# Regrouped weight splits, row additions moved in GpSimd's order, and a cheaper e^x - 1 in a fused three-stage kernel

### What is the reference?

```python
h = s4d_tokens(log_dt, x, B, inv_A_real, A_imag)     # (16, 128, 1024): 2 Re sum_n C_n (e^{dtA} - 1)/A * e^{dtA l}
h = concatenate([h, txt], axis=1)                    # (16, 256, 1024)
h = h + attn(layernorm(h))                           # h @ Win.T, 4 mixer layers of width 128, h @ Wout.T + bout
h = h + ffn(layernorm(h))                            # 1024 x 1024 base + top-2 of 8 rank-16 experts

# one mixer layer
y = silu(layernorm(h) * l1w + l1b); h = h + sconv(y) * scl      # complex decaying scan along the sequence
y = layernorm(h) * l2w + l2b;       h = h + silu(y @ w1.T + b1) @ w2.T + b2
```

### Which lines change?

- **Expert weights.** Three pieces are split in each of the 8 steps (ScalarE high, GpSimd two low, VectorE one low behind its two last products of a step), where it was four pieces in six steps. The last load's pieces are finished behind the loop. Wout lies first in the packed weights now, so its two column sums and the bias sum are taken in other steps.
- **Mixer.** The transposes of the feed-forward half write the second half of bank 7. VectorE's first product of a step no longer waits for the second half's scaled transposes. TensorE's order of the feed-forward matmuls and of the scan's centering is changed, and most of the filler matmuls (`keep_clock`) are gone. Part of the rotation tables moves to the end of the filter stage and to VectorE.
- **Expert stage.** GpSimd's additions of a bias to a whole row come behind the gate of a slot. VectorE takes the level and the residual of tile 1 earlier. Tile 0 computes one more base chunk ahead of the transpose of its gated low-rank part.
- **Filter stage.** e^x comes from the decay table's column of power 1, and e^x - 1 = (e^x + 1) tanh(x/2) replaces a quotient with a reciprocal. A square moves to ScalarE.

```diff
-WF_BASE, WF_AG = 0, KC * VOC
-WF_OUT = WF_AG + KC * AG
-WF_B = WF_OUT + VOC
+WF_OUT, WF_BASE = 0, VOC
+WF_AG = WF_BASE + KC * VOC
+WF_B = WF_AG + KC * AG
...
-            issue(dve.tensor_scalar(S(OMT), S(T), -1.0, 1.0, ALU.mult, ALU.add))
+            dve.wait_ge(grown, 1)
+            issue(dve.scalar_tensor_tensor(S(EM1), E, 1.0, S(T), ALU.add, ALU.mult))
...
-            issue(dve.reciprocal(S(Q), S(OMT)))
...
-            issue(dve.scalar_tensor_tensor(S(EM1), S(T), 2.0, S(Q), ALU.mult, ALU.mult))
-            dve.tensor_scalar(center[:], ident[:], -1.0 / DIM, None, ALU.add).then_inc(center_made, 1)
-            settle(0)
-            issue(dve.tensor_scalar(S(E), S(EM1), 1.0, None, ALU.add))
...
-        weights_ps = [banks[:, 6 + k % 2].rearrange("p (c d) -> p c d", d=DIM) for k in range(1 + DEPTH)]
+        weights_ps = [banks[:, b].rearrange("p (c d) -> p c d", d=DIM) for b in (6, 7, 6, 5, 6)]
...
-                return banks[:, 1 if k else 2, 0:SEQ]
+                return banks[:, 7, SEQ:2 * SEQ] if k else banks[:, 2, 0:SEQ]
...
             def slot(t, p, after):
+                pool.wait_ge(low_made, made(t, 1))
+                row_bias(t)
+                if t == 0:
+                    biased_row(2)
                 if after > 0:
-                    row_part(t + 1)
+                    row_scale(t + 1)
+                if t == 0:
+                    biased_row(TILES - 1)
...
             pool.wait_ge(z_lo_made, 2)
-            biased_row(TILES - 1)
-            row_part(0)
+            for k in range(1, SPLITS):
+                split_low(PIECES - SPLITS + k)
+            biased_row(1)
+            row_scale(0)
             row_rstd(0, UNITS + 1)
             slots(pool, slot)
...
-                if i >= 2:
-                    split_low((i - 1) * GROUP - 1)
...
                 dve.wait_ge(y_made, one + 1)
-                if two is not None:
-                    dve.wait_ge(y2_made, two + 1)
                 dve.tensor_tensor(turned_y, ...)
...
+                if i > 0:
+                    split_low(i * SPLITS - 1)
+                if i == 1:
+                    dve.wait_ge(late_projected, 1)
+                    dve.wait_ge(late_rotations, 1)
+                    double_one(dve, step, rot, rotated_late, 1, SEQ // 4, SEQ)
...
             row_stats(0)
-            row_low(0, 0)
+            row_low(0, 0, [0])
+            row_level(1)
+            row_low(0, 0, [1])
+            residual(1)
             normalize(0, UNITS + 1)
-            row_level(1)
-            residual(1)
             row_stats(1)
             slots(dve, slot)
...
-                base(t, p, [2])
+                early = 3 if t > 0 else 4
+                base(t, p, range(2, early))
                 turn_low(t)
-                base(t, p, [3, 4, 5])
+                base(t, p, range(early, 6))
...
-                if i >= 2:
-                    keep_clock(4 if i == 2 else 8, 7)
                 if first_leads(i):
+                    if i > 2:
+                        keep_clock(4, 6)
                     turn_normal(0, one)
-                if two is not None:
+                    state_before_mix(one)
+                    if two is not None:
+                        turn_normal(1, two)
+                        state_before_back(two)
...
+                        hidden(two)
+                else:
                     turn_normal(1, two)
                     state_before_back(two)
...
+                    hidden(two, [0])
+                    turn_normal(0, one)
+                    hidden(two, range(1, FC))
+                    back(two)
+                    state_before_mix(one)
...
                 center_mix(one)
-                if two is not None and before < FC:
-                    back(two, range(before, FC))
+                if two is not None and first_leads(i):
+                    back(two)
```

More of the change, by code:

```diff
@@ L200, in tokens_and_projection @@
         g2 = sb(ctx, "g2", [P, TOK, BATCH])
-        small = sb(ctx, "small", [P, 20, TOK])
+        small = sb(ctx, "small", [P, 18, TOK])
         half = sb(ctx, "half", [P, DEPTH])
@@ L258, in tokens_and_projection @@
         mag_made = sem(ctx, "mag_made")
+        grown = sem(ctx, "grown")
         trig_made = sem(ctx, "trig_made")
@@ L289, in tokens_and_projection @@
         CONSTS = 8
+        ONE = NA + NB1 + 1
+        assert POWERS[ONE] == 1
         TURN_STEPS = 2
@@ L367, in tables @@
                 if q == 0:
-                    pool.wait_ge(mag_made, NJ)
+                    pool.wait_ge(grown, 1)
+                    pool.wait_ge(mag_made, NJ - 1)
                 else:
@@ L433, in _ @@
             row_rstd(0, slice(0, BATCH))
+            double(pool, step, rot, rotation_products, slice(EARLY_LAYERS, DEPTH), EARLY, SEQ // 8)
             row_rstd(1, slice(BATCH, BATCH + 1))
@@ L461, in _ @@
             S = lambda k: small[:, k]
-            X, THETA, K, R, RHO, DT, EAR, T, OMT, EM1, E, S2, ER_, EI, PAR2, AR2, A2, Q, AR, TA = range(20)
+            X, THETA, K, R, RHO, DT, EAR, T, EM1, S2, TA, ER_, EI, PAR2, AR2, A2, Q, AR = range(18)
+            E = mag[:, :, ONE]
             p_im, c_ab = par[:, 1], par[:, 2:4]
@@ L493, in _ @@
             dve.wait_ge(act_small, 3)
-            issue(dve.tensor_scalar(S(OMT), S(T), -1.0, 1.0, ALU.mult, ALU.add))
+            dve.wait_ge(grown, 1)
+            issue(dve.scalar_tensor_tensor(S(EM1), E, 1.0, S(T), ALU.add, ALU.mult))
             dve.wait_ge(turns_steps, 1)
             dve.tensor_scalar(whole_turns, turns[:], ROUND, None, ALU.add).then_inc(rounded, 1)
-            settle(0)
-            issue(dve.reciprocal(S(Q), S(OMT)))
+            dve.tensor_scalar(center[:], ident[:], -1.0 / DIM, None, ALU.add).then_inc(center_made, 1)
             part_of_turn(0)
-            settle(0)
-            issue(dve.scalar_tensor_tensor(S(EM1), S(T), 2.0, S(Q), ALU.mult, ALU.mult))
-            dve.tensor_scalar(center[:], ident[:], -1.0 / DIM, None, ALU.add).then_inc(center_made, 1)
-            settle(0)
-            issue(dve.tensor_scalar(S(E), S(EM1), 1.0, None, ALU.add))
             issue(dve.reciprocal(S(Q), S(A2)))
@@ L525, in _ @@
             issue(dve.tensor_tensor(hs_ps[:, 1], first_ps[:, 1], both[:, 0], ALU.add))
-            dve.wait_ge(act_small, 5)
-            mul(TA, S(S2), S(S2))
-            mul(EI, S(EI), S(E))
+            dve.wait_ge(act_small, 6)
+            mul(EI, S(EI), E)
+            mul(TA, S(TA), E)
             settle(1)
-            mul(TA, S(TA), S(E))
-            settle(0)
             issue(dve.tensor_tensor(both[:], wider(S(EI)), hs_ps, ALU.mult))
+            settle(1)
             issue(dve.scalar_tensor_tensor(S(ER_), S(TA), -2.0, S(EM1), ALU.mult, ALU.add))
@@ L543, in tables @@
                 if q == 0:
-                    dve.wait_ge(mag_made, NJ)
+                    dve.wait_ge(mag_made, NJ - 1)
                     dve.wait_ge(g_made, 2)
@@ L617, in _ @@
         def _(act):
-            X, THETA, K, R, RHO, DT, EAR, T, OMT, EM1, E, S2, ER_, EI = range(14)
+            X, THETA, K, R, RHO, DT, EAR, T, EM1, S2, TA, ER_, EI = range(13)
             act.wait_ge(consts, CONSTS)
@@ L625, in _ @@
             act.activation(small[:, T], small[:, X], ACT.Tanh, scale=0.5).then_inc(act_small, 1)
+            act.activation(mag[:, :, ONE], small[:, X], ACT.Exp).then_inc(grown, 1)
             for j, steps in enumerate(POWERS):
-                if steps > 0:
+                if steps > 0 and j != ONE:
                     act.activation(mag[:, :, j], small[:, X], ACT.Exp, scale=float(steps)).then_inc(mag_made, 1)
@@ L683, in _ @@
             act.wait_ge(dve_small, R_CLAMPED)
+            act.activation(small[:, S2], small[:, R], ACT.Sin, scale=0.5).then_inc(act_small, 1)
             act.activation(small[:, EI], small[:, R], ACT.Sin).then_inc(act_small, 1)
-            act.activation(small[:, S2], small[:, R], ACT.Sin, scale=0.5).then_inc(act_small, 1)
+            act.wait_ge(act_small, 4)
+            act.activation(small[:, TA], small[:, S2], ACT.Square).then_inc(act_small, 1)
             sines(0)
@@ L809, in layers_and_experts @@
         UNITS = DEPTH * BATCH
-        PIECES = LOADS * SPLITS
-        GROUP = 4
-        assert PIECES == GROUP * (UNITS - 2)
+        assert LOADS == UNITS
         squares = [buf(f"squares{n}", [P, CH, P]) for n in (1, 2)]
@@ L820, in layers_and_experts @@
         rotated = conv_im[:].rearrange("p (k m) -> p k m", k=2)
+        rotated_late = kT[:, KC:KC + 2]
         conv_re = buf("conv_re", [P, SEQ])
@@ L920, in layers_and_experts @@
         row_b_made = sem(ctx, "experts_row_b_made")
+        row_half_made = sem(ctx, "experts_row_half_made")
         y_done = sem(ctx, "experts_y_done")
@@ L954, in layers_and_experts @@
         block = ctx.enter_context(nc.Block())
-        LATE_NEEDED = [0, 4, 6, 7]
+        LATE_NEEDED = [0, 1, 3, 4]
         def halves(i):
@@ L978, in layers_and_experts @@
         GATE_STEPS = 9
```

(89 more changed lines are left out.)

1 line of the change is left out of this document (added).

### What does the profiler show before the change?

The page is one execution under the profiler, slowest core; times in us unless marked ns, Lnnn a source line. Parts: engine busy times, 40 slices in busy tenths (PEclk is TensorE's granted clock), DMA queues, the critical chain, the costliest instruction groups (busy, mean ns, idle before and its releaser), DMA issues. The chain is left out here.

```text
span 227.1 us, 3603 instructions; the slowest of 8 cores (224.6 to 227.1 us)
## 1 busy us (share of the span) xinstructions
PE 187.6 (83%) x1186; PEld 165.5 (73%) x1186; DVE 139.1 (61%) x322; ACT 122.2 (54%) x307; POOL 128.4 (57%) x211
## 2 busy tenths in 40 slices
PE   0055299989978869999999999927889999999994
PEld 0055199979977758799799788826778888888882
DVE  0999999898957724755856774716324634634402
ACT  3999477979553687879778787640203003003000
POOL 3858879999953457899999987441004004004000
PEclk9999569999999997999999999995999999999999
DMA  4895000000002860434270000000001101101102
GB/s 83 161 314 201 1 1 3 0 0 3 0 0 40 227 211 4 129 83 157 113 248 7 3 1 0 3 1 0 0 0 49 47 0 45 51 0 42 50 0 92
DMA packets 4385, 13.45 MB, mean 59 GB/s; under 512 B 912, under 2 KB 1296, under 8 KB 4112
## 3 DMA queue, kind: packets, MB, share of 16 engines
q1 hardware_dynamic: 4368, 13.24, 19.5%
HBM read 11.14 MB, written 2.10 MB: 58 GB/s over the span
## 5 line engine op out<-in xcount | busy, mean ns | idle before, releaser
L1575 PE MATMUL banks<-wf,x_hi 128*128 128x512 f32 x128 | 37.5, 410 | 0.0
L737 PE MATMUL k_ps<-xs,ys 128*128 128x128 f32 (+1 forms) x256 | 32.1, 287 | 5.1 <-POOL ys L382 4.3
L737 PEld LDWEIGHTS k_ps<-xs,ys 128*128 128x128 f32 x256 | 31.4, 204 | 5.9 <-issue 5.8
L1575 PEld LDWEIGHTS banks<-wf,x_hi 128*128 128x128 f32 x128 | 24.3, 196 | 5.5
L1045 POOL TENSOR_TENSOR row<-row,kT 128x1024 f32<-128x1024 f32 x4 | 9.5, 2385 | 26.9 <-ACT row L1405 26.9
L1575 PE MATMUL banks<-wf,x_lo 128*128 128x512 f32 x64 | 21.2, 403 | 0.0
L1535 PE MATMUL banks<-y2l,w 128*128 128x256 f32 x64 | 17.3, 418 | 0.7 <-ACT y2l L1353 0.4
L382 POOL TENSOR_TENSOR ys<-w_im,n 128x512 f32<-128x512 f32 x16 | 17.2, 1080 | 0.5
L1030 POOL TENSOR_TENSOR wf<-wf_raw,wf 128x472 fp32r<-128x472 f32 x14 | 17.2, 1253 | 0.5 <-POOL rot L108 0.5
L1362 ACT ACTIVATE s<-banks,b_sb 128x256 f32<-128x256 f32 x32 | 14.3, 474 | 5.6 <-PE banks L1535 5.5
L1025 POOL TENSOR_TENSOR l_rstd<-var,minus_half 128x2 f32<-128x2 f32 x18 | 12.6, 704 | 7.6 <-ACT squares L1331 7.6
(11 more groups left out here) (222 smaller groups left out, 460.4 us busy)
## 6 DMA issues: line engine op xcount, KB each, us to landing
wf_raw<-in_experts SPq DMA_DIRECT2D x6, 708.0 KB, 5.4
out<-row SPq DMA_DIRECT2D x8, 256.0 KB, 2.0
w_raw<-in_experts SPq DMA_DIRECT2D x2, 708.0 KB, 4.9
row<-in_txt SPq DMA_DIRECT2D x2, 512.0 KB, 8.0
w<-in_w_t SPq DMA_DIRECT2D x1, 1024.0 KB, 10.9
w_raw<-in_w_n SPq DMA_DIRECT2D x1, 1024.0 KB, 12.7
kT<-in_row_bias SPq DMA_DIRECT2D x2, 512.0 KB, 7.4
win_sb<-in_win_n SPq DMA_DIRECT2D x1, 512.0 KB, 5.3
```

Of the source, the lines that this page charges most:

```text
L737: mm = pe.matmul(to, y[:, r, part, h:h + 2].rearrange("p h b c -> p (h b c)"), x[:, r, h:h + heads].rearrange("p h b a -> p (h b a)"), sta ...
L1575: mm = pe.matmul(dst[:, half(h)], x, w, start=(start and k == 0), stop=(stop and k == 2))
```

### How fast was the old version?

| what | value |
|---|---|
| time, median of 3 runs | 229.54 us (229.1 to 231.08) |
| profiled execution: its own time, and its span | 228.87 us, 227.1 us |
| TensorE busy | 187.6 us, 83% of the span |
| VectorE, ScalarE, GpSimd busy | 139.1, 122.2, 128.4 us |
| granted TensorE clock, 0 to 20, 20 to 30, 30 to 40 us | 1.00, 0.63, 0.85 |
| granted TensorE clock, 80 to 90, 90 to 150 us | 0.83, 1.00 |
| granted TensorE clock, 150 to 160, 160 to 227 us | 0.66, 1.00 |

### What was expected?

TensorE was taken to set the end from about 150 us, the mixer before it being a chain through all engines. Gains of 7.0 + 3.0 + 1.0 = 11.0 us from 229.5 gave 218.5 us, range 213.5 to 223.5 us.

### Did it help?

New time over old: 1.0407, so slower.

| kernel | median | range | executions |
|---|---|---|---|
| before | 229.32 us | 227.91 to 231.08 | 4 |
| changed | 238.66 us | 238.35 to 239.13 | 4 |

The changed kernel is slower: ratio 1.0407, 95% interval 1.028 to 1.0534. The ratio and its interval count only the executions in which neither die ran behind the other. In all four, at least half of the cores ran a long stretch at a reduced granted clock: all eight in the profiled one (239.13 us, span 237.3 us) and four to six in the others. That is the subject of most of what follows.

A forecast was written before the change was run, and what follows sets the result against it.

The forecast's parts named there:

- a falling clock: Mixer: with most filler matmuls gone, 35 us of slowed matmuls cost 24 us, about 242 us; slower by over 1%: 0.03.
- The doubling on VectorE: Mixer step 1: it partly takes back perhaps 1 us gained by earlier centering and lighter ScalarE and GpSimd steps.
- The expert stage: Start of the expert stage: waits and slow clock go, 9.0 us, less 2.0 us taken off, a gain of 7.0 us.
- TensorE's wait for the level of tile 1: Expert stage start: taking the level first and moving a row addition behind the gate removes nearly all of 5.23 us.
- the half clock behind it (2.4 us): Expert stage, behind the 5.23 us pause: the next 15 matmuls took 5.90 us, should take 3.51; 2.4 us come back.
- the stop of 1.39 us ahead of the transpose of the gated part: Expert stage: one more base chunk covers this 1.39 us stop of TensorE.
- The 2.0 us taken off: Expert stage: deducted for GpSimd's two last low pieces and a row addition, for which tile 1's residual waits.
- The mixer: Mixer: scan's first product earlier in every second step, 2.5 us, plus perhaps 1 us, partly taken back: 3.0 us.
- The filter stage: Filter stage: VectorE loses a 0.94 us reciprocal and small operations; GpSimd is nearly as full, so 1.0 us gained.

The follow-up runs named there:

- the unaltered kernel: The changed kernel with nothing altered, timed again beside its variants: 234.74 us on chip 2, 224.9 us on chip 14.

### Why was the prediction wrong, point by point?

**The main cause: a granted clock of 0.81 of full speed that stayed to the end, 13.8 us.** The prediction said 218.5 us, and 238.66 us came. The changed kernel took 238.66 us where at least half of its cores, all eight in the profiled execution, fell to 0.81 of full clock at about 104 us, and 224.9 us on a chip where none did, while the kernel before took 229.3 and 229.6 us beside them. Within one execution on a third chip, two cores at 0.81 ended at 232.4 to 232.5 us and the six undisturbed ones at 221.5 to 222.5 us. The mixer and the expert stage, by VectorE's first and last product of the scan (L1298 before, L1313 after, L1315 with the doubling on GpSimd), on the slowest core of each profiled execution:

| | first | last | end | mixer | rest |
|---|---|---|---|---|---|
| before | 78.6 | 136.9 | 227.1 | 58.3 | 90.2 |
| changed, as first measured | 78.4 | 146.0 | 237.3 | 67.6 | 91.3 |
| changed, no core at 0.81 | 78.3 | 142.3 | 223.2 | 64.0 | 80.9 |
| and with the doubling on GpSimd | 78.4 | 136.0 | 216.9 | 57.6 | 80.9 |

The second and third lines are one program: 0.81 cost 3.6 us in the mixer and 10.4 us behind it, more than the whole gain of the expert stage.

The prediction had named a falling clock as the strongest way to the other side, but gave it a chance of 0.03 for slower, put it down to the missing filler matmuls, and priced it at the half clock for 35 us (242 us). The side and the size came out near, and that is luck, for the mechanism didn't: it was a third level, held for 130 us. In the sum itself no term stood for it. With the fillers (matmuls whose result nobody reads) put back the kernel took 225.2 and 225.9 us and without them 224.9 us. So where 0.81 stays away the fillers buy nothing: they kept off a second fall to the half clock, and took 2.0 us in the last four steps of the mixer.

What brings 0.81 is settled in part. The program has a share in it: on one chip the changed kernel had a pair of cores there in six of six executions, and the kernel before, on the same chip, in none of seven. Something outside the program has a share too: on another chip neither had it, in four and seven executions. That may be the chip or the time, as each chip was used at one time only. Which part of the change does it is open. What the three profiled executions with 0.81 have in common is that it began as TensorE came to a stop of 0.7 to 2 us between two steps of the mixer, behind a stretch of matmuls without a gap; the kernel without 0.81 had such stops too. Not sufficient by itself is TensorE's pause of 4.9 us at the start of mixer step 2, with the fall to half clock behind it and the common return: all were there, on all eight cores, in the run with the fillers put back (a pause of 4.0 us), and in the unaltered kernel on the chip without 0.81. With the doubling of layer 1's rotation back on GpSimd there is no such pause, and that variant was never at 0.81 in eight executions, but on chips where the unaltered kernel had none or wasn't run.

Of the 0.81 the Trainium skill says (TensorE: Matmul & The Clock Gate, section "Seeing it yourself") that a limiter of peak current takes a whole die to 13/16 of the clock, 1.95 GHz, when three of its cores run dense matmuls, and holds it there while the load lasts. The level agrees with this case (0.81) and so does that it stays; that it takes a whole die does not: cores 2 and 3 stood at 0.81 while 0 and 1 of the same die stood at 1.00, and in the first measurement the cores that were spared were pairs too (6 and 7 at a mean clock of 0.960 and 0.954, with 4 and 5 of their die at 0.860 and 0.852). That current is the reason is the page's word; no run here shows it.

**The doubling on VectorE: 6.5 us, where it was to take back part of 1 us.** This is the step that was wrong in the schedule itself, and it alone puts the time above the range of 213.5 to 223.5 us: the kernel took 224.9 us where the clock never stood at 0.81, and 218.43 us on the same chip with the doubling given back to GpSimd. The prediction said that doubling layer 1's rotation on VectorE at the end of step 1 "partly takes back" a gain of about 1 us. In the kernel before, put there alone, it takes 2.1 us and costs nothing (229.6 against 229.41 us). In the changed kernel it stands behind VectorE's weight split, which moved to the same place, and beside GpSimd's splits: 4.9 us for the same operations, the next normalization late, TensorE idle 4.93 us, and then some 4 to 7 us at half clock. Neither piece was new in size: the split takes 0.64 us beside an idle GpSimd, the doubling 2.1, together 2.7 us. In the changed kernel, beside GpSimd's splits, the two filled VectorE for 6.5 us (87.64 to 94.15 us). So by an estimate from these numbers the overlap with GpSimd makes most of the pause, and not the order alone; no run measured the two apart. The Trainium skill (SBUF — State Buffer, section "SBUF: two separate sides") states that VectorE and GpSimd share one pair of ports, as an exclusive lock that the one who starts first holds for a whole instruction; it counts a VectorE operation with two SBUF inputs among those that need it, against a GpSimd operation that reads SBUF. The trace agrees: the pair of such operations that took 0.61 us beside an idle GpSimd took 2.53 us beside two of its splits, 2.36 us together, and each of the two ended within 0.2 us of one of the splits.

**The expert stage: 9.3 us, where 7.0 were counted.** Right in mechanism, by the row of the table with no core at 0.81. TensorE's wait for the level of tile 1 (5.23 us), the half clock behind it (2.4 us) and the stop of 1.39 us ahead of the transpose of the gated part all went: 90.2 to 80.9 us. The 2.0 us taken off for GpSimd's two last splits and a row addition, on which tile 1's residual hangs, were not due: VectorE waited 0.15 us for that addition, and TensorE had base matmuls to do meanwhile.

**The mixer: 0, where 3.0 us were counted.** The prediction said that the scan's first product would start earlier in every second step. It did, in the even steps. With the doubling back on GpSimd, from step 5's scan to step 6's took 6.20 us on core 1, where it had been 7.80. But from step 6 to step 7 it took 9.33 us, where it had been 8.29. Over the whole mixer the even steps came out 4.0 us shorter and the odd ones 4.0 us longer: core 1 took 56.3 us before and 56.3 us after. The order in the trace gives the likely reason, which no run tested by itself: in an even step all second feed-forward matmuls now come behind the scan's centering, so that half ends later, and TensorE then waits (1.73 us ahead of step 3, 0.7 to 0.8 us ahead of steps 5 and 7) for the odd step's normalized rows. The prediction read one step and multiplied it; the chain runs over two.

**The filter stage: about 0.9 us, where 1.0 was counted.** The scan's first product starts at 78.5 us in the kernel before (median of the eight cores) and at 77.5 us (as changed) or 77.7 us (with the doubling on GpSimd) behind the change. On the slowest core it is only 78.6 to 78.4 us, as the core that ended last behind the change was also the one that came latest to this point.

So the three terms, 11.0 us, came out as 9.3, 0 and about 0.9, and with the doubling back on GpSimd the kernel takes 218.43 us, 11.2 us under the kernel before. Of the 1.0 us between, about 0.7 us lies with the slowest core: before, the half clock (0.83 between 80 and 90 us) made its mixer 2.0 us longer than that of the middle core, and with the doubling on GpSimd a half clock ahead of 104 us did so by 1.3 us. The likeness to the 218.5 us of the prediction is partly luck, as one term was too small and one too large. To that the kernel as changed adds 6.5 us for the pause and, where it comes, 13.8 us for the clock.

### What carries over to other kernels?

When a change moves two pieces of work to the same free place, cost them together, on the engine that takes them and on the one that it shares a port with: here 2.1 us of work became 4.9 us, and cost 6.5 us of time. A gain read in one step of a chain that alternates between two halves has to be followed into the next step before it is multiplied. And a time on all eight cores can hang on a clock level that neither the code nor one chip shows. So look at the granted clock of every core of every execution first, and run the kernel in question beside its variants on the same chip, or the variants' clocks prove nothing.

### What did the runs show of the hardware that wasn't expected?

- A third level of TensorE's clock, 0.81, that once taken stayed to the end of the program, for up to 130 us; only some 3 us at half clock, soon after its start, lay in between. It took cores in pairs (0 and 1, 2 and 3, 4 and 5, 6 and 7), from one pair to all eight. The same program had it in four of four and six of six executions at two times and in none of four at a third, on another chip.
- It began at different places, at 102 to 105 us in one profiled execution and near 135 us in another of the same program, but both times as TensorE came to a stop between two steps of the mixer.
- At 0.81 the expert stage's base matmuls took 4.73 us for 18, against 4.21 us (4.86 against 4.29 us in the first tile): 12 to 13% more, where the ratio of the clocks alone would give 23%. The whole stretch behind the mixer took 91.3 against 80.9 us, 13% more.
